# A selective scan in a four-stage kernel: sum over the states by TensorE in batches instead of by a product per channel on GpSimd

## The diff under test

- **Who makes the scan input.** POOL now makes it for channels 2 to 59, each after an ACT copy; DVE for the other six. `dbx` has 3 buffers.
- **No product with C per channel** for channels 0 to 55. The states of 28 channels stay in a ring. For a batch of 14 channels PE takes the 64 values of C of 8 tokens (x the two images of a pair; other rows are zero) as stationary and 14 channels x the same 8 tokens of the states as moving operand (112 columns): `cross`. That gives all 8x8 pairs of tokens, of which the diagonal is wanted. There are 128 such matmuls for a batch, in 4 chunks of 32, spread over 11 steps of the loop (batch 3: over the last 6).
- ACT copies each chunk to `crossed` (`copy_cross`), and PE selects the diagonal by 8 matmuls with columns of the identity (`pick`), two picks a batch. DVE multiplies the result by the gate (`gate_batch`), now computed before the loop. After the loop PE applies `W_out` per batch (`mix_batch`).
- Channels 56 to 63 keep the old way (product, one-hot sum), 256 columns a matmul now, at the end of the loop.
- Weights for the new order are built on chip by POOL and PE during the convolution; many tiles move into the shared `pool` tile. POOL zeroes `c_placed` (4096 columns) and `crossed` (2048 columns) after the first layer norm and places C by four copies.
- ACT's Silu table is loaded before `xs` is copied, its Exp table after the pieces are made.

```diff
+BATCH, BATCHES = 14, 4
+LAST = BATCH * BATCHES
+CHUNKS, PLACES, STEP = 4, 16, 8
...
         def on_pool(e):
-            return e % GROUPS == GROUPS - 1 and e < DI - 1
+            return 2 <= e < DI - 4
...
+        def cross_upto(b, i):
+            if b < BATCHES - 1:
+                return min(32 * CHUNKS, 32 * CHUNKS * (i + 1) // 11)
+            return (18, 36, 56, 78, 102, 128)[i]
...
 # POOL
-            for e in range(DI - 2):
-                to, of = product(e)
-                pool_e.tensor_tensor(to, of, cn, ALU.mult).then_inc(prod_ready, 1)
-                if g == 0 and j < PER - 1:
-                    added(j)
+            for e in range(DI):
+                if on_pool(e):
+                    n = on_pool_upto(e) - 1
+                    pool_e.wait_ge(delta_copied, n + 1)
+                    if e >= 3:
+                        pool_e.wait_ge(scanned, e - 2)
+                    pool_e.tensor_tensor(dbx[e % 3], bx, delta_wide[n % 2], ALU.mult).then_inc(pool_dbx_ready, 1)
+            for e in range(LAST, DI - 2):
+                pool_e.wait_ge(scanned, e + 1)
+                of = state[e % RING]
+                pool_e.tensor_tensor(of, of, cn, ALU.mult).then_inc(prod_ready, 1)
...
 # ACT
+            def copy_cross(b, k):
+                act.wait_ge(cross_done, CHUNKS * b + k + 1)
+                if b:
+                    act.wait_ge(pick_done, 2 * (b - 1) + pair + 1)
+                act.activation(to[:, side, :, 0:BATCH * STEP], bank(k % 2)[:, 0:448], ACT.Copy).then_inc(cross_copied, 1)
             for e in range(DI):
+                act.wait_ge(delta_spread, e + 1)
+                if on_pool(e):
+                    act.activation(delta_wide[n % 2], slot(e), ACT.Copy).then_inc(delta_copied, 1)
                 act.activation(decay[:, :, 1:HW], decay[:, :, 1:HW], ACT.Exp, ...).then_inc(da_ready, 1)
+                if e >= BATCH + 2:
+                    for k in chunks_done(*place_in_batch(e)):
+                        copy_cross(b, k)
...
 # DVE
+            def gate_batch(b):
+                dve.wait_ge(pick_done, 2 * b + 2)
+                dve.tensor_tensor(mine, bank(0)[:, 0:2 * 128], mine, ALU.mult).then_inc(batch_gated, 1)
             for e in range(DI - 1):
                 if not on_pool(e + 1):
                     added(e + 1)
                 scan(e)
+                if e >= BATCH + 12 and (e - 12) % BATCH == 0 and (e - 12) // BATCH <= BATCHES - 1:
+                    gate_batch((e - 12) // BATCH - 1)
...
 # PE
+            def cross(b, at):
+                if rest_at == 0 and q == 0:
+                    if k == 0 and b: pe.wait_ge(batch_gated, b)
+                    if CHUNKS * b + k >= 2: pe.wait_ge(cross_copied, CHUNKS * b + k - 1)
+                pe.matmul(bank(k % 2)[quad(c), q * 112:(q + 1) * 112], c_placed[:, col:col + 32],
+                          in_ring[:, first:first + BATCH, q, t0:t0 + STEP], start=r == 0, stop=r == 1)
+            def pick(b, pair):
+                pe.wait_ge(cross_copied, CHUNKS * b + 3 + pair)
+                for i in range(STEP):
+                    pe.matmul(bank(0)[...][:, :, i], mine[:, :, i], ident[...][:, :, i], start=True, stop=True)
             for e in range(DI):
                 spread_delta(e)
-                if j and g == 3: add_products(j - 1, 0)
-                if j > 1 and g == 0: add_products(j - 2, 1)
+                if e >= BATCH + 2:
+                    for at in range(done, cross_upto(b, i)):
+                        cross(b, at)
+                    if b < BATCHES - 1 and 11 <= i <= 12:
+                        pick(b, i - 11)
+            for pair in range(2): pick(BATCHES - 1, pair)
+            for e in range(LAST, DI - 2):
+                pe.wait_ge(prod_ready, e - LAST + 1)
+                for q in range(PAIRS): add_late(e, q)
+            for b in range(BATCHES - 1): mix_batch(b)
+            # late products of channels 62 and 63, then mix_batch(3), then the late gate's share
```

More of the change, by code:

```diff
@@ L97, in region @@
             used[phase] = a + n
-            assert used[phase] <= 31 * 1024
+            assert used[phase] <= POOL
             return pool[:, a:a + n]
@@ L425, in _ @@
             layer_norm(0)
+            bring_in(ACT.Silu, 2)
             act.wait_ge(xs_done, 1)
             act.activation(xs, bank(4, 2), ACT.Copy).then_inc(xs_ready, 1)
-            bring_in(ACT.Exp, 2)
+            act.wait_ge(gate_in_done, 1)
+            act.activation(gate, bank(6, 2), ACT.Silu).then_inc(gate_ready, 1)
             for c in range(2):
@@ L464, in _ @@
-            act.activation(gate, slot(DI - 3), ACT.Silu).then_inc(gate_ready, 1)
-            bring_in(ACT.Sqrt, 3)
+                if e >= BATCH + 2:
+                    b, i = place_in_batch(e)
+                    for k in chunks_done(b, i):
+                        copy_cross(b, k)
+            act.wait_ge(late_gate_in, 1)
+            act.activation(gate_late, bank(2)[:, 0:HW], ACT.Silu).then_inc(late_gate_ready, 1)
+            bring_in(ACT.Sqrt, 4)
             layer_norm(1)
@@ L816, in filters, with turn_out_rows @@
                         ins.then_inc(z_done, 1)
+            def turn_out_rows():
+                pe.wait_ge(ssmw_in, 16)
+                pe.wait_ge(places_ready, 2 + BATCHES + 1)
+                for b in range(BATCHES + 1):
+                    ins = pe.matmul(bank(0)[:, b * C:(b + 1) * C],
+                                    by_row[:, b * 128:(b + 1) * 128], wt["w_out"][:, 0:C], start=True, stop=True)
+                ins.then_inc(rows_done, 1)
             def keep_warm(n, at=7):
@@ L874, in _ @@
                 turn(*chunk)
+                if n == 0:
+                    pe.wait_ge(x_in, 16 * HALVES)
+                    pe.wait_ge(rows_ready, 1)
+                    pe.matmul(bank(0), ident, xq[:, :], start=True, stop=False)
                 if n:
@@ new lines, in add_late, with mix_batch @@
+            def add_late(e, q):
+                n = e - LAST
+                return pe.matmul(bank(3)[quad(q), 0:HW], chosen[:, PER - 1 - n:3 * PER - 1 - n],
+                                 state[e % RING][:, q * HW:(q + 1) * HW], start=False, stop=e == DI - 1)
+            mix = bank(4).rearrange("p (h s w r) -> p s w h r", h=HALVES, s=2, w=8)
+            def mix_batch(b):
+                pe.wait_ge(batch_gated, b + 1)
+                for s in range(2):
+                    at = (2 * b + s) * 128
+                    pe.matmul(mix[:, s], w_mix[:, at:at + 128], gate[:, b * HW:(b + 1) * HW],
+                              start=False, stop=False)
@@ new lines, in _ @@
+            pe.wait_ge(scanned, DI - 2)
+            pe.wait_ge(weights_ready, 7 + BATCHES)
+            for half in range(HALVES):
+                ins = pe.matmul(bank(2)[:, 0:HW], w_gate_late[:, half * 128:(half + 1) * 128],
+                                tn[:, half * HW:(half + 1) * HW], start=half == 0, stop=half == 1)
+            ins.then_inc(late_gate_in, 1)
+            for pair in range(2):
+                pick(BATCHES - 1, pair)
+            pe.wait_ge(chosen_ready, 2)
+            pe.matmul(bank(3)[:, 0:HW], zero_bf[:, 0:128], zero_bf[:, 0:HW], start=True, stop=False)
@@ L987, in _ @@
+            for e in range(LAST, DI - 2):
+                pe.wait_ge(prod_ready, e - LAST + 1)
+                for q in range(PAIRS):
+                    add_late(e, q)
+            pe.wait_ge(scanned, DI - 1)
+            pe.matmul(bank(4), zero_bf[:, 0:128], zero_bf[:, :], start=True, stop=False)
+            for b in range(BATCHES - 1):
+                mix_batch(b)
             for c in range(2):
```

314 lines of the change are left out of this document (197 added, 117 removed).

## What the kernel has to compute

```
xs, z  = split(t @ W_in);  delta = xs @ W_delta;  Bv = xs @ W_B;  Cv = xs @ W_C
state[d,n] = exp(delta[d] * A[d,n]) * state[d,n] + delta[d] * Bv[n] * xs[n]     (token after token)
y[d]   = sum over n of state[d,n] * Cv[n]
out    = (y * silu(z)) @ W_out
```

## The kernel as it stood

| | |
|---|---|
| median of 3 runs | 363.74 us (362.99 to 364.17) |
| span of the profiled execution, first to last instruction | 361.9 us |
| median less span: what lies around the instructions | 1.8 us |
| conv stage, up to its last instruction | 0 to 80 us |
| scan stage up to the residual, L672 | 80 to 298.4 us |
| rest | 298.4 to 361.9 us |
| busy in 150 to 200 us: DVE, POOL, PE, ACT | 50.0, 47.0, 31.3, 22.2 us |
| mean granted clock of PE, whole kernel | 0.760 |

### Its profile

The page is one execution under the profiler, slowest core; times in us unless marked ns, Lnnn a source line. Parts: engine busy times, 40 slices in busy tenths (PEclk is TensorE's granted clock), DMA queues, the critical chain, the costliest instruction groups (busy, mean ns, idle before and its releaser), DMA issues. The chain is left out here.

```text
span 361.9 us, 3935 instructions
## 1 busy us (share of the span) xinstructions
PE 262.7 (73%) x1390; PEld 98.7 (27%) x1396; DVE 284.2 (79%) x229; ACT 165.3 (46%) x263; POOL 186.1 (51%) x92
## 2 busy tenths in 40 slices
PE   7898999987934576547755765575567588788983
PEld 2356777754300000000000000000000144235630
DVE  1189999904799999999999999999999974204731
ACT  1067777743645344534444444444344250425431
POOL 2300000000079999999999999999999840000000
PEclk9999999999985565565555556555555699899998
DMA  6100000000210000000000000000000000000001
GB/s 213 48 2 0 2 2 2 2 2 0 60 29 0 0 0 0 0 0 3 0 0 1 0 0 1 2 0 0 0 0 0 2 0 1 12 18 0 0 0 29
DMA packets 2498, 3.88 MB, mean 11 GB/s; under 512 B 687, under 2 KB 1712, under 8 KB 2480
## 3 DMA queue, kind: packets, MB, share of 16 engines
q1 hardware_dynamic: 2216, 3.45, 3.3%
q10 hardware_dynamic: 264, 0.20, 0.2%
HBM read 2.59 MB, written 0.26 MB: 8 GB/s over the span
## 5 line engine op out<-in xcount | busy, mean ns | idle before, releaser
L359 POOL TENSOR_TENSOR pool<-pool 128x1024 f32<-128x1024 f32 x62 | 144.6, 2352 | 96.5 <-DVE pool L645 96.5
L645 DVE TENSOR_TENSOR_SCAN pool<-ps,pool 128x1024 f32<-128x1024 f32 x63 | 143.8, 2283 | 0.6 <-ACT ps L461 0.5
L954 PE MATMUL ps<-pool,picks 96*128 96x512 bf16 x120 | 59.1, 593 | 72.9 <-DVE pool L645 72.9
L459 ACT ACTIVATE ps<-ps,ssmw 128x1020 f32<-128x1020 f32 x64 | 69.4, 1084 | 74.4 <-DVE pool L634 74.3
L960 PE MATMUL ps<-pool,chosen 128*32 128x512 f32 x256 | 60.0, 1033 | 0.8 <-DVE pool L662 0.8
L634 DVE TENSOR_TENSOR pool<-pool,ps 128x1024 f32<-128x1024 f32 x49 | 58.5, 1195 | 0.8 <-PE ps L935 0.8
L954 PEld LDWEIGHTS ps<-pool,picks 96*128 96x128 bf16 x120 | 7.8, 109 | 146.0 <-DVE pool L645 146.0
L412 ACT ACTIVATE pool<-ps 128x1024 f32<-128x1024 f32 x36 | 34.9, 1022 | 13.2 <-PE ps L857 13.2
L228 DVE TENSOR_TENSOR pool<-pool 128x2048 f32<-128x2048 f32 x18 | 40.1, 2285 | 0.9 <-ACT pool L395 0.9
L857 PE MATMUL ps<-cst,pool 128*128 128x128 f32 x288 | 35.4, 275 | 1.6 <-DVE pool L228 1.6
L353 POOL TENSOR_TENSOR pool<-pool 128x1024 f32<-128x1024 f32 x15 | 35.2, 2345 | 0.2 <-ACT pool L447 0.2
(11 more groups left out here) (132 smaller groups left out, 190.7 us busy)
## 6 DMA issues: line engine op xcount, KB each, us to landing
ssmw<-ssm_w_dram SPq DMA_DIRECT2D x1, 896.0 KB, 8.8
pool<-pool SPq DMA_DIRECT2D x12, 64.0 KB, 2.0
offw<-offset_w_dram SPq DMA_DIRECT2D x1, 576.0 KB, 6.7
cst<-const_dram SPq DMA_DIRECT2D x1, 426.0 KB, 7.2
xq<-x_dram SPq DMA_DIRECT2D x2, 128.0 KB
convw<-conv_w_dram SPq DMA_DIRECT2D x1, 144.0 KB, 7.1
pool<-w_up_dram SPq DMA_DIRECT2D x2, 64.5 KB
out_dram<-fin SPq DMA_DIRECT2D x1, 128.0 KB
```

The costliest lines, as they stand in the source:

```text
L359: pool_e.tensor_tensor(to, of, cn, ALU.mult).then_inc(prod_ready, 1)
L459: act.activation(decay[:, :, 1:HW], decay[:, :, 1:HW], ACT.Exp, scale=wt["a"][:, PER * g + j:PER * g + j + 1]).then_inc(da_ready, 1)
L645: dve.tensor_tensor_scan(state[e % GROUPS], slot(e), dbx[e % GROUPS], 0.0, ALU.mult, ALU.add)\
L954: ins = pe.matmul(slot(e)[:, column_half(c)], picks[:, j * 128:(j + 1) * 128], stack[0:96, g * SEQ + c * BANK:g * SEQ + (c + 1) * BANK], s ...
```

## A guess before measuring

DVE was taken to bound the scan stage. The walk put the residual at 278.4 instead of 298.4 us: -20.0 on a 361.9 span gives 341.9, plus 1.8 is 343.7, taken as 342; range 328 to 358.

## On the chip

The edit saved 4.7% of the run time.

The changed kernel takes 346.5 us (median of 4 runs, 345.58 to 347.23) against 363.37 for the kernel before in the same comparison: a ratio of 0.953 (95% interval 0.9487 to 0.9573). Forecast were 342 us and a range of 328 to 358. The profiled execution took 347.23 us and spans 345.4.

A forecast was written before the change was run, and what follows sets the result against it.

The forecast's parts named there:

- What bounds the kernel: Scan stage: DVE, busy 50.00 of 50.00 us, sets the pace at 3.05 us a channel; PE waits for DVE.
- POOL's pace: Loop after the change: one 128x1024 product per channel on POOL sets the pace at 2.32 us.
- The four candidates: Loop, per channel: DVE 2.285 us, POOL 2.32, ACT 2.2, three PSUM slots 2.31 or 2.18; all within 0.15.
- Ahead of the loop: Before the first scan: gate matmuls add 0.8 us, new convolution work costs 0, at most 1; first scan at 99.5.
- Cross matmuls: PE in the loop: four take 0.30 us at full clock (0.23 to 0.54); half-clock steps 2.8 us, losing 0.5 each.
- Both clock levels in the cross steps: PE in the loop: half of the steps at the high clock, half at the low one.
- Picks: PE in the loop: each takes 2.1 us at full clock, by L887, and 3.5 at half.
- A gating: Late picks delay the next spread and DVE waits: 1.25 us lost a batch at full clock, 4.9 at half.
- Scan 59: End of the loop: 237.9 plus 8 for cross steps, 9 for gatings, 1 for heavier steps: starts at 256.
- Tail: Behind scan 59: PE ends it with picks, one-hot sums and output matmuls; residual at T+22.4 = 278.4.
- T: Predicted start of scan 59, 256 us, from which the times behind the loop are counted.
- Behind the residual: After the residual add: what follows is unchanged; zeroing of `wbd` on POOL (0.52 us) hides before the attention step.

The follow-up runs named there:

- run 8: Changed kernel with the scan inputs of three channels of four given back to DVE, sums staying on TensorE: 382.97 us, ratio 1.0531 to the kernel before.
- run 9: Changed kernel with output weights built later, contiguous pick weights, picks spread over 5 steps and the gate product one scan later: 333.55 us, ratio 0.92.
- run 1: Changed kernel with POOL's two products for the output weights waiting until DVE made the convolution's last sampling chunk: 343.89 us, ratio 0.9445 to the kernel before.
- run 4: Changed kernel with wider picks, each matmul streaming 128 down to 16 identity columns instead of 16, weights still strided: 346.32 us, ratio 0.9495 to the kernel before.
- run 5: Changed kernel with ACT writing chunks token by token, so that pick weights are contiguous instead of 8 elements apart: 338.93 us, ratio 0.9323 to the kernel before.
- run 6: Changed kernel with contiguous pick weights and widened picks (72 streamed columns on average) together: 333.20 us, ratio 0.9236 to the kernel before.
- run 10: To run 9: cross matmuls write 14 channels side by side in PSUM, ACT copies runs of 14 on both sides, picks widened: 327.0 us, ratio 0.9001.
- run 11: As run 10, but picks stream 16 columns as in the changed kernel: 328.31 us, ratio 0.9052 to the kernel before.

## Review

### Why the prediction was right, and where its terms were off

- **What bounds the kernel: right.** DVE set the pace; run 8 shows it, where the old pace of 3.31 us comes back and 36.5 us with it.
- **POOL's pace, 2.32 us a channel: right**, 2.314 measured over 24 scans. The four candidates did stand that close: with ACT's copies 0.4 us longer (run 9) DVE waited for POOL 16 times.
- **Ahead of the loop:** the first scan came at 102.57 instead of 99.5. The convolution alone was 3.3 later, costed at 0 and at most 1; what follows it was 0.2 shorter than my walk. I looked whether POOL's, ACT's and PE's new work lay in waits, and it did, but not whether POOL's would slow down the engine beside it. About 2 us of the 3.3 come back in every trace of this convolution, the rest is the clock of this execution (run 1).
- **Cross matmuls: oversized.** I took 0.30 us for four at full clock and lost 9 us in 35 steps. At 1.00 eight instructions, which are four matmuls, take 0.22 us (24 in 0.78 us, 52 in 1.54), and at 0.50 at most 0.45 (24 in 1.35): the lower bound from L867. Steps at half clock, spread and cross matmuls with PE never idle, start 2.24 us apart (209.89, 212.13, 214.38), where I had 2.8 (at least 2.4) and the pace is 2.32. So no scan was late for them. The Trainium skill, page "TensorE: Matmul & The Clock Gate", Part 3, says that weight loads overlap running matmuls only when the row group differs; my estimate by that page was 0.40 for four. The trace does not agree: the weight loads of 32 columns hide behind matmuls of all 128 rows, as in the L867 row.
- **Both clock levels in the cross steps: right** (0.65 to 0.83 in the six windows between 132 and 234 us without the picks, 0.73 on average). The premise that a PE kept full gets the high clock failed in the picks: from 165 to 170 us PE is busy 5.00 of 5.00 us at a granted clock of 0.50.
- **Picks: undersized, the term that failed most.** I took 2.1 us at full clock by L887 and 3.5 at half. In the changed kernel they are 3.78 at either level; L887's weights are contiguous, these were 8 elements apart, and runs 4 to 6 show that this is the difference. "Wrong if picks with strided weights take over 5 us" had named the risk and set it too high. A gating cost 4.8 us instead of 3, 14.3 for three instead of 9. My walk for a gating at half clock gave 4.9, so its mechanism held (picks late, spread behind them late, DVE idle); what failed is the 1.25 that I had for the half of them at full clock, and a strided pick is as slow there.
- **Scan 59** came at 254.9 instead of 256.0: +3.1 in front, +5.3 for gatings, -9 for steps that cost nothing, -0.5 for the rest.
- **Tail:** T + 28.4 instead of T + 22.4. That PE and not DVE ends it was right. 3.4 of the 6.0 us are the picks (7.58 for 4.2), 2.2 the one-hot sums, 4.87 for 2.7, which ran at 0.54 behind the picks where I had expected the high clock; at 1.00 in run 10 they take 2.80. By my own terms the move of the end from DVE to PE took 3.2 us back (22.4 less 16.1 and 3.14), not 2.9; the 2.9 enters no other sum.
- **Behind the residual** 62.1 us instead of 63.5: PE was at 1.00 there throughout (0.92 and 0.96 before, with 0.57 from 314 to 318 us), and the first feed-forward's last matmuls took 2.78 us instead of 3.35, 0.6 of the 1.4. Not forecast, and not tested by itself.

Together: forecast 343.7 before rounding down, +3.1 (front), -4.2 (loop), +6.0 (tail), -1.4 (behind) = 347.2; the profiled execution took 347.23. The rounding to 342, for a tail at the high clock, had the wrong sign. That the total came within 4.5 us of the forecast is in part luck: cross matmuls costed too high and picks costed too low cancelled by about 9 us.

### What to carry to other kernels

Price a matmul by a row whose operands are laid out as its own, weights above all: one with contiguous float32 weights stood for a strided one here and was half its time. When the engines around a loop are within a few per cent of one another, place matters more than amount: the same two picks, 7.6 us of PE work, cost 4.8 us of time in pieces of 3.8 and about nothing in pieces of three or four matmuls. Work moved into another engine's wait is free only if it doesn't slow down the engine that is not waiting.

### What the runs showed of the hardware that I had not expected

- 128x128 float32 weights with a stride of 8 elements: 236 ns an instruction (load and a matmul of 16 to 128 columns) at a granted clock of 1.00 as at 0.50 (run 4). Contiguous: 116 ns at 1.00 and 214 at 0.50 (run 5).
- The granted clock with contiguous weights: in run 5 (16 columns) 0.50 in the loop's first picks with PE never idle, in run 6 (72 on average) 1.00 in the same picks. In the tails of runs 5 and 11 picks of 16 columns ran at 1.00 too, for 1.85 and 3.84 us, and the clock was down behind those of run 11. No rule for the clock follows from these rows.
- ACT's copy of 448 columns: 0.54 us with runs of 14 or 112 on both sides, 0.96 with writes 128 elements apart. PE's writes to PSUM 14 elements apart cost nothing measurable.
- POOL and DVE, both with two SBUF operands: POOL's 256 columns took 2.66 us instead of 0.62, DVE's 6144 columns 8.82 instead of 6.69 (run 1). Beside DVE's scans, which read one operand from PSUM, POOL's product took 2350 ns, and the same 2.35 us at 167.51, where DVE stood idle.
